# First steps of a recurrent slot stage reordered, and a bias load moved, in a four-block kernel on one core

**Profiler page.** One profiled execution on the slowest core, in us unless ns is written; L12 is line 12 of the kernel. 1 busy time (PEld: TensorE's weight loads), 2 busy tenths in 40 slices (PEclk: granted clock), 3 DMA queues, 4 the chain that ended last, 5 costly groups with the idle time before them and its releaser, 6 DMA issues.

```text
span 1230.3 us, 17204 instructions
## 1 busy us (share of the span) xinstructions
PE 1072.2 (87%) x5754; PEld 868.3 (71%) x5754; DVE 718.2 (58%) x1793; ACT 391.7 (32%) x739; POOL 351.0 (29%) x289
## 2 busy tenths in 40 slices
PE   7899889999768885899999999999997369999990
PEld 5567667577557763688888877888884269998990
DVE  5566745766636654655555554545556446676664
ACT  2122132131226641333333332433322223333330
POOL 2414153050514431011111100111243715545610
PEclk8999999999879996999999999999998689999995
DMA  9001033000165562100000000000011565546316
GB/s 337 9 0 35 0 120 106 0 1 1 62 207 166 184 206 84 35 1 1 1 1 1 1 1 1 1 1 1 18 54 63 188 199 165 165 118 205 105 52 222
DMA packets 73264, 95.81 MB, mean 78 GB/s; under 512 B 6128, under 2 KB 59632, under 8 KB 73072
## 3 DMA queue, kind: packets, MB, share of 16 engines
q1 hardware_dynamic: 58576, 65.35, 16.8%
q0 software_dynamic: 14624, 29.64, 7.6%
HBM read 66.23 MB, written 28.74 MB: 77 GB/s over the span
## 4 chain that ended last, share of the span: by engine, by line
PE 51%; DVE 14%; another core or an unknown queue 12%; issue 8%; ACT 4%; DMA 4%; SPq 4%; POOL 2%; DVEq 0%; ACTq 0%; POOLq 0%
PE PS L207 12%; PE PS L209 11%; PE PS L208 11%; PE PS L1826 6%; PE PS L1711 2%; PE PS L1799 2%; PE PS L1596 2%; PE PS L1683 2%; POOL rstd L923 1%; ACT HB L1121 1%; DMA S<-routed 1%; DVE act L686 1%; DVE hs L665 1%; PE PS L1806 1%
## 5 line engine op out<-in xcount | busy, mean ns | idle before, releaser
L923 POOL TENSOR_TENSOR rstd<-ve,minus_half 128x4 f32<-128x4 f32 x40 | 45.3, 1132 | 354.1 <-DVE ve L1183 223.0
L562 POOL DMA_INDIRECT results<-S,place_of x80 | 77.6, 970 | 197.5 <-DVE S L710 113.1
L207 PE MATMUL PS<-xt,split 128*128 128x256 f32 x312 | 90.1, 289 | 10.3 <-issue 7.2
L1826 PE MATMUL PS<-VP,HB 128*128 128x257 f32 x384 | 86.4, 383 | 4.7 <-DVE VP L1522 4.7
L209 PE MATMUL PS<-xt,split 128*128 128x256 f32 x312 | 88.9, 285 | 0.0
L208 PE MATMUL PS<-xt,split 128*128 128x256 f32 x312 | 88.8, 285 | 0.0
L1826 PEld LDWEIGHTS PS<-VP,HB 128*128 128x128 f32 x384 | 72.0, 190 | 19.5 <-DVE VP L1522 9.9
L930 POOL DMA_INDIRECT routed<-S,dest x64 | 65.2, 1019 | 58.2 <-DVE dest L1286 40.9
L635 ACT ACTIVATE act<-PS,colv 128x256 f32<-128x256 f32 x84 | 39.8, 474 | 117.3 <-PE PS L209 90.2
L207 PE MATMUL PS<-split,hs 128*128 128x256 f32 x184 | 60.7, 330 | 14.0 <-DVE hs L665 12.2
L1602 PE MATMUL PS<-ones_bf 128*128 128x512 bf16 x200 | 56.8, 437 | 16.8 <-DMA routed<-S,dest 13.7
(11 more groups left out here) (338 smaller groups left out, 2890.0 us busy)
## 6 DMA issues: line engine op xcount, KB each, us to landing
S<-routed SPq DMA_DIRECT2D x44, 264.0 KB, 2.8
HB<-results SPq DMA_DIRECT2D x16, 512.0 KB, 6.5
routed<-blank SPq DMA_DIRECT2D x20, 264.0 KB, 4.6
raw<-gate_w SPq DMA_DIRECT2D x8, 512.0 KB
raw<-up_w SPq DMA_DIRECT2D x8, 512.0 KB
raw<-down_w SPq DMA_DIRECT2D x8, 512.0 KB
X<-x SPq DMA_DIRECT2D x4, 512.0 KB
raw<-m_w SPq DMA_DIRECT2D x8, 256.0 KB
```

The source lines that it names most:

```text
L207: pe.matmul(out_, a[1], b[0], start=first, stop=False)
L562: pool.indirect_dma_start(out=results[m], out_offset=bass.IndirectOffsetOnAxis(ap=place_of[:, i, a:a + 1], axis=0), in_=moe[m].y[:, i, a], ...
L923: pool.tensor_tensor(rstd[h][:], ve[h][:], minus_half[:], ALU.pow).then_inc(sem(name), 1)
L1826: ins = pe.matmul(bank(h, j)[:, 0:D + 1], HB[h][:, m, j * P:(j + 1) * P], VP[h][:, m, 0:D + 1], start=m == 0, stop=m == TT - 1)
```

**Starting point.**

| what | us or share |
|---|---|
| median of three runs | 1231.49 (1230.3 to 1231.74) |
| profiled execution, its own time | 1232.07 |
| span of the profile | 1230.3 |
| TensorE (PE) busy | 1072.2, 87% |
| VectorE (DVE) busy | 718.2, 58% |
| ScalarE (ACT) busy | 391.7, 32% |
| GpSimd (POOL) busy | 351.0, 29% |
| chain of waits that ended last | PE 51%, DVE 14% |

**Reference program.**

```python
# x: 4 batches of 512 rows of 256
x = x + tanh(g_xattn[0]) * local_attention(layernorm(x), ctx)
x = x + tanh(g_ffn[0])   * experts0(layernorm(x))          # 8 experts, best 2 of each row

# recurrent slot attention: the slots are the normalised rows of x
slots = layernorm(x); Pn = rmsnorm(ctx, input_norm_w)
k_proj = Pn @ Wk.T;   v_proj = Pn @ Wv.T
for _ in range(3):
    sn = rmsnorm(slots, slot_norm_w)
    scores = einsum('bkd,bmd->bkm', sn @ Wq.T, k_proj) * SCALE
    attn = softmax(scores, axis=-2)
    attn = attn / (attn.sum(-1, keepdims=True) + EPS)
    slots = gru_cell(einsum('bkm,bmd->bkd', attn, v_proj), slots, wih, whh, bih, bhh)
x = x + tanh(g_xattn[1]) * slots

# second experts: up to the down bias
h = silu(xf @ gate_w[e] + gate_b[e]) * (xf @ up_w[e] + up_b[e])
y = sum_e probs[:, e] * (h @ down_w[e] + down_b[e])
x = x + tanh(g_ffn[1]) * y
```

**Patch.** In the lists of the recurrent stage, TensorE makes the second batch's keys (`kk1`) after the first scores instead of ahead of the first batch's slots, and VectorE's and ScalarE's parts of it follow. GpSimd splits the recurrent weights (`weights0`) ahead of the power for the first slots. VectorE's low part of the second turned context (`ctxT1`) comes after the first slots, and the combine of the third batch in the second half-step, after that of the fourth. The third batch's gathered rows go to `SN` instead of the place of the first batch's rows, and are loaded without waiting for the first combine; semaphores and counts follow. SyncE starts the load of the down bias ahead of the first rows of the second experts instead of behind them.

```diff
--- before.py
+++ after.py
@@ -59,20 +59,20 @@
 
 
 ORDER_C = {
-    "pe": ("ctxT0 gt0 kk0 wih0 ctxT1 kk1",
+    "pe": ("ctxT0 gt0 kk0 wih0 ctxT1",
            "0:slotT0 6:ctxT2 7:ctxT3 8:xnT0 9:xnT1 -ha 6:final0 7:final1 6:kk2 7:kk3 6:slotT2 7:slotT3 -ra 8:logits0 9:logits1 "
-           "12:final2 !6,7:ss -na 6,7:ss 8:lt0 9:lt1 !6,7:rsb !6,7:scores -za 6,7:rsb 6,7:scores -hb 6,7:-rb upd 0:slotT1 !6,7:-rb "
-           "12:xnT2 uT -nb 12:logits2 9:rank0 10:rank1 -zb 12:lt2 13:final3 13:rank2 13:xnT3 13:logits3 13:lt3 13:rank3"),
+           "12:final2 !6,7:ss -na 6,7:ss 8:lt0 9:lt1 !6,7:rsb !6,7:scores 0:kk1 -za 6,7:rsb 6,7:scores -hb 6,7:-rb upd 0:slotT1 !6,7:-rb "
+           "12:xnT2 6,7:-nb uT !6,7:-nb 12:logits2 9:rank0 10:rank1 -zb 12:lt2 13:final3 13:rank2 13:xnT3 13:logits3 13:lt3 13:rank3"),
     "act": ("ctxT0 gt0 whh0 kk0 wih0 ctxT1",
-            "=zb 0:slotT0 6:ctxT2 7:ctxT3 8:xnT0 9:xnT1 -ha 6:kk2 7:kk3 6:slotT2 7:slotT3 sq hi -ra 8:lt0 9:lt1 rs 0:kk1 -na expA expB "
+            "=zb 0:slotT0 6:ctxT2 7:ctxT3 8:xnT0 9:xnT1 -ha 6:kk2 7:kk3 6:slotT2 7:slotT3 sq hi -ra 8:lt0 9:lt1 rs -na expA expB 0:kk1 "
             "8:exp0 9:exp1 -za -hb 0:slotT1 -rb 12:xnT2 uT -nb 12:lt2 13:exp2 13:xnT3 13:lt3 13:exp3"),
-    "dve": ("ctxT0 gt0 kk0 combine0 slotsA0 slotsB0 wih0 ctxT1",
-            "=zb 0:slotT0 6:ctxT2 7:ctxT3 6:stats0 7:stats1 8:xnT0 9:xnT1 12:stats2 6:kk2 7:kk3 6:final0 7:final1 "
-            "6:slotT2 7:slotT3 lo ve 0:combine1 -ga 8:chooseA0 9:chooseA1 12:final2 maxA maxB vp 0:kk1 0:slotsA1 0:slotsB1 0:combine2 -za "
-            "1:combine3 2:ctx2 3:ctx3 4:slotsA2 4:slotsB2 5:slotsA3 5:slotsB3 8:chooseB0 9:chooseC0 9:chooseB1 10:placeB0 "
+    "dve": ("ctxT0 gt0 kk0 combine0 slotsA0 slotsB0 wih0",
+            "=zb 0:slotT0 0:ctxT1 6:ctxT2 7:ctxT3 6:stats0 7:stats1 8:xnT0 9:xnT1 12:stats2 6:kk2 7:kk3 6:final0 7:final1 "
+            "6:slotT2 7:slotT3 lo ve 0:combine1 -ga 8:chooseA0 9:chooseA1 12:final2 maxA maxB vp 0:kk1 0:slotsA1 0:slotsB1 -za "
+            "1:combine3 1:combine2 2:ctx2 3:ctx3 4:slotsA2 4:slotsB2 5:slotsA3 5:slotsB3 8:chooseB0 9:chooseC0 9:chooseB1 10:placeB0 "
             "10:chooseC1 11:placeB1 upd 0:slotT1 12:xnT2 -gb uT 9:placeA0 10:placeA1 12:chooseA2 13:chooseB2 13:stats3 13:chooseC2 13:final3 "
             "13:placeA2 13:placeB2 13:xnT3 13:chooseA3 13:chooseB3 13:chooseC3 13:placeA3 13:placeB3"),
-    "pool": ("slotsA0 weights0",
+    "pool": ("weights0 slotsA0",
              "6:final0 7:final1 ve 0:slotsA1 12:final2 -ha 10:scatA0 11:scatB0 11:scatA1 2:ctx2 3:ctx3 4:slotsA2 5:slotsA3 -hb 11:scatB1 "
              "13:final3 13:scatA2 13:scatB2 13:scatA3 13:scatB3"),
 }
@@ -281,9 +281,11 @@
         rows_of = [HB[n % 2][:, 4 * (1 - n // 2):4 * (2 - n // 2), :].rearrange("p a b -> p (a b)").rearrange("p (k j d) -> p k j d", k=2, d=D)
                    for n in range(B)]
 
-        def rows_in(m, n):
-
-            return rows_of[n if m == 1 else n % 2]
+        def rows_in(m, n, kk):
+
+            if m == 0 and n == 2:
+                return SN[kk][:]
+            return rows_of[n if m == 1 else n % 2][:, kk]
 
         def logits_sb(h):
             return HB[h][0:E, HC - 1]
@@ -861,8 +863,8 @@
             def results_in(m, n, h):
 
                 for kk in range(2):
-                    sp.dma_start(rows_in(m, n)[:, kk], results[m][(kk * B + n) * T:(kk * B + n + 1) * T].rearrange("(j p) d -> p j d", p=P))\
-                      .then_inc(sem(f"rows{h}" if m == 0 or n < 2 else f"second_in{h}"), 16)
+                    sp.dma_start(rows_in(m, n, kk), results[m][(kk * B + n) * T:(kk * B + n + 1) * T].rearrange("(j p) d -> p j d", p=P))\
+                      .then_inc(sem(f"rows{h}" if n < 2 else f"second_in{h}"), 16)
 
             moe_sp(sp, 0)
             for n, h in of_pair[0]:
@@ -871,13 +873,14 @@
                 sp.dma_start(residual(n, h)[:], x_base[0, n].rearrange("(j p) d -> p j d", p=P)).then_inc(sem(f"second_in{h}"), 16)
                 sp.dma_start(context_in(n, h)[0], ctx_in[n].rearrange("(j p) d -> p j d", p=P)).then_inc(sem(f"second_in{h}"), 16)
             for n, h in of_pair[1]:
-                sp.wait_ge(sem("combined"), n - 1)
+                if n == B - 1:
+                    sp.wait_ge(sem("combined"), 2)
                 results_in(0, n, h)
             sp.wait_ge(sem("batch_c"), B)
             for e in range(2):
                 raw_in(sp, 1, e)
+            sp.dma_start(DB[:], down_b.rearrange("e d -> (e d)").partition_broadcast(P).rearrange("p (e d) -> p e d", d=D)).then_inc(sem("cw_raw"), 16)
             first_group_in(sp, 1)
-            sp.dma_start(DB[:], down_b.rearrange("e d -> (e d)").partition_broadcast(P).rearrange("p (e d) -> p e d", d=D)).then_inc(sem("cw_raw"), 16)
             moe_sp(sp, 1)
             for pair in range(PAIRS):
                 for n, h in of_pair[pair]:
@@ -1125,8 +1128,8 @@
                     act.activation(RT[h][:, 0], banks(h, 0), ACT.Copy).then_inc(sem("uT_hi"), 1)
                 elif stage in ("ha", "hb"):
                     d = "ab".index(stage[1])
-                    if stage == "ha" and n < 2 and it == 0:
-                        act.wait_ge(sem("combined"), n + 3)
+                    if stage == "ha" and n == 1 and it == 0:
+                        act.wait_ge(sem("combined"), 3)
                     act.wait_ge(sem("gru_ps"), 4 * (C * q + d) + 1)
                     act.activation(gate_slot(h, d, 1), bank(h, 0), ACT.Identity, bias=gbias[:, 4 + d:5 + d], scale=0.5).then_inc(sem("hn_out"), 1)
                 elif stage in ("ra", "rb"):
@@ -1308,7 +1311,7 @@
             def context(n, h):
 
                 ctx_t, to = context_in(n, h)
-                dve.wait_ge(sem("context_in") if n < 2 else sem(f"second_in{h}"), 32)
+                dve.wait_ge(sem("context_in") if n < 2 else sem(f"second_in{h}"), 32 if n < 2 else 64)
                 for j in range(TT):
                     ins = dve.bn_stats(st6[h][:, j], ctx_t[:, j])
                 step(ins)
@@ -1431,19 +1434,15 @@
             def combine(m, n, h):
 
                 x_t = residual(n, h) if m == 0 else last_residual(n, h)
-                if m == 0 and n >= 2:
-                    dve.wait_ge(sem(f"second_in{h}"), 32)
-                elif m == 0:
+                if m == 0 and n < 2:
                     dve.wait_ge(sem(f"x_in{h}"), 16 * (PAIRS + 2))
-                if m == 0:
-                    dve.wait_ge(sem(f"rows{h}"), 16 * 2 * (n // 2 + 1))
-                elif n < 2:
-                    dve.wait_ge(sem(f"rows{h}"), 16 * 2 * (PAIRS + 1))
+                if n < 2:
+                    dve.wait_ge(sem(f"rows{h}"), 32 * (m + 1))
                 else:
-                    dve.wait_ge(sem(f"second_in{h}"), 32 + 16 * 2)
+                    dve.wait_ge(sem(f"second_in{h}"), 32 + 32 * (m + 1))
                 for kk in range(2):
                     for j in range(TT):
-                        ins = dve.scalar_tensor_tensor(out=x_t[:, j], in0=rows_in(m, n)[:, kk, j], scalar=share[m][:, n, j, kk:kk + 1],
+                        ins = dve.scalar_tensor_tensor(out=x_t[:, j], in0=rows_in(m, n, kk)[:, j], scalar=share[m][:, n, j, kk:kk + 1],
                                                        in1=x_t[:, j], op0=ALU.mult, op1=ALU.add)
                         if kk == 1 and j == TT - 1:
                             ins.then_inc(sem("combined"), 1)
@@ -1471,7 +1470,7 @@
                 elif stage == "combine":
                     combine(0, n, h)
                 elif stage == "slotsA":
-                    dve.wait_ge(sem("combined"), n + 1)
+                    dve.wait_ge(sem("combined"), n + 1 if n < 2 else B)
                     spread(h, residual(n, h), 1e-5)
                 elif stage == "slotsB":
                     if n < 2:
```

**Estimate beforehand.** TensorE was taken to stand still or work ahead of the path at the starts of the recurrent and second expert stages, both on the chain: 1231.5 - 14.3 - 10.5 = 1206.7, rounded to 1207 us, range 1200 to 1215.

**Outcome.** The kernel now needs 2.4% less time.

| | before | after |
|---|---|---|
| median, us | 1231.62 (1230.3 to 1233.13) | 1202.57 (1200.36 to 1203.75) |
| profiled execution, span, us | 1230.3 | 1198.5 |
| TensorE busy | 1072.2, 87% | 1063.6, 89% |

The ratio is 0.9762 (95% interval 0.9743 to 0.978): 29 us faster, 27 to 32 by the interval. Forecast were 24.8 us less, 1207 us with a range of 1200 to 1215. So the time lies in the range, and the gain is larger than the forecast.

The account below looks back on a forecast made before the run.

Parts of the forecast that it names:

- 14.3 us at the start of the recurrent stage: Start of the recurrent stage: slots' turn starts 15.8 us earlier, less about 1 us and 0.5 us; net gain 14.3 us.
- 10.5 us at the start of the second experts: Start of the second expert stage: bias loaded ahead of the first rows ends TensorE's 9.60 us idle; 10.5 us with slow clock.
- The slot operations get 3.0 us shorter: First batch's slots on VectorE: four operations take about 1.4 instead of 4.42 us with GpSimd's split ahead; 3.0 us less.
- The turn of the slots starts as soon as they are ready: TensorE, first batch's slots: fillers move into the wait for the slots, turn starts near 466 instead of 481.81, 15.8 us earlier.
- The keys overfill the first softmax wait by about 1 us: TensorE, first softmax wait: the second batch's keys' product moves there and overfills it by about 1 us.
- The third batch's combine costs 0.5 us: Second half-step: the third batch's combine, twice 1.67 us, moves in; 0.5 us allowed against the gain.
- The slower rival: TensorE, restarted with less filling, gets half its clock over 52 us of work: 1259 us; chance of slower 0.02.

**Why the prediction held, and what it left out.**

The forecast named two gains, 14.3 us at the start of the recurrent stage and 10.5 us at the start of the second experts, 1207 us in all. The kernel took 1202.57: the direction and the range held, both named gains were there, and a third one was missed. With the missed edit taken back, which is the change that the forecast had priced, the kernel took 1206.6 us. That this is so close is in part luck, as errors of opposite sign in the first gain offset each other (below).

**Main cause of the outcome.** Three waits of TensorE went or got shorter, and all of them stood in the chain that ended last.

- *Start of the recurrent stage, 14.7 us.* TensorE made the second batch's keys, and fillers (matmuls that only fill a wait) behind them, ahead of turning (transposing) the first batch's slots, though those slots were ready long before (VectorE's last slot operation ended near 469.0 us, the turn started at 481.81). A half-step is one iteration of one batch, and its root step is VectorE's short operation on the slots' sums of squares. From the first combine of expert results to the root step of the second half-step three kernels with the old start took 63.8 to 65.9 us (mean 64.9), three with the new one 50.1 to 50.2. With the keys alone moved behind the first scores it took 54.6, 10.2 less than that mean, and the kernel came to 1223.87 us instead of 1232.08. With the weight split alone moved it took 60.4, 4.4 less. So the order on TensorE is most of it. No run moved the third batch's combine alone.
- *Bias of the second experts, 11.6 us.* VectorE waited for a load that SyncE had queued behind the first rows. With that load alone moved ahead the kernel took 1220.92 us instead of 1232.08; with it alone put back into the changed kernel 1212.67 instead of 1202.57. From the first rows to the end it is 248.3 to 251.1 us in five kernels with the load behind, and 237.9 to 238.2 in three with it ahead. VectorE first reads the bias at 1002.8 us in the trace of before, though it waited for it until 994.2 ahead of its first expert; whether moving this wait nearer to the use would do as well, no run shows.
- *Half-steps 6 and 7, about 5.5 us, not forecast.* See the step that was missed.

Point by point:

- *The slot operations get 3.0 us shorter once GpSimd's split is out of their way.* Right: 4.42 to 1.38 us. The trace of before shows how: of the four equal operations (durations min/median/max in ns), one took 3451 and the others 402 to 404.

```profile
L1195 DVE TENSOR_SCALAR S<-X,mv,rstd x4: 402/404/3451, 464.6 to 468.6; 128x256 f32<-128x256 f32 x4
```

  GpSimd's split ran from 464.47 to 467.87, and the long operation ended about there: VectorE was stopped for one whole GpSimd instruction, not slowed over four. The Trainium skill, "SBUF — State Buffer", section "SBUF: two separate sides", says that GpSimd and a VectorE operation in a two-port mode, or with two SBUF inputs, share a pair of ports under an exclusive lock: whichever starts first has it for its whole instruction, and the other fully blocks. The times of this trace agree, with 3451 ns for the blocked operation and 404 for the ones behind it; in which mode the operation ran, no row shows.

- *The turn of the slots starts as soon as they are ready.* Right. In the changed kernel it started 8.1 us after the first combine (467.35 less 459.25). In the kernel before it was 23.9, but 22.5 and 23.0 in two other traces with the old start, so the 15.8 us that the forecast took are 15.0 against the mean of the three. One reading of the forecast was off: the keys' product had waited not for VectorE's part of the keys but for its part of the turned context, which stood behind the slot operations and a weight split in VectorE's list.

- *The keys overfill the first softmax wait by about 1 us.* Right: the keys and twelve fillers ended at 490.07, and VectorE had the values ready at 488.92, so 1.15 us.

- *The third batch's combine costs 0.5 us in the second half-step.* Wrong in sign. There it cost nothing that can be seen: it ends at 529.78, 0.58 us after the update product, but TensorE had the rest of a gate product to do until 531.99 anyway. And it had been a cost where it stood before, which the forecast left out: in the kernel before the first update product ended at 510.17 us and VectorE, still in that combine, took it up at 511.95; in the changed kernel it took it up at once. That is 1.8 us gained.

- *The slower rival: TensorE, restarted with less filling, is granted half its clock for 52 us of work.* It came in small. Behind the earlier turn the lower level lasted until about 478 us, and the 16 matmuls of the first sums of squares took 3.54 us in the changed kernel; the slower clock stood there in the trace of before too, but with only the gate's product of half-steps 6 and 7 moved they took 1.94:

```profile
472.00:475.50 3.50, 3.50 (x17) 3.50 (x18) 1.21 (x2) 0.00 (x0) 0.00 (x0) 0.50 0.00 0
```

```profile
487.05 1.94 PE L1799 MATMUL PS<-ones,S 128*128 128x1 f32 x16 [3.33 <-DVE HTS L1490]
```

  From the turn to the first root step it is 6.2 to 7.8 us in three traces with the old start and 8.0 to 8.2 in three with the new one, so about 1.2 us are lost there. The terms as measured, 15.0 less 1.15 and 1.2, and 1.8 more, make 14.5 us beside the 14.7 of the stretch.

- *The bias: 10.5 us.* Right in kind, 1.1 us too small. TensorE's gap of 9.60 us went, and with it the lower clock behind the gap: in the changed kernel the clock is granted at 1.00 from 961 us on, with the load put back at 0.83 for 13.5 us behind the gap. The forecast had left 0.9 us for that clock; in the trace of before it was 0.89 over the 13.5 us behind the gap, with the load put back 0.83, which is an estimated 1.5 to 2.3 us.

- *The step that was missed: a third reordering.* The sum had no term for one edit in the list of TensorE. In half-steps 6 and 7 the second half of the new gate's product now stands ahead of the turned updates. TensorE waits for VectorE's updates ahead of turning them; here is the turn of half-step 7, with the wait in brackets, first of the kernel before, then of the changed one:

```profile
768.25 1.61 PE L1596 MATMUL PS<-ident,SN 128*128 128x128 f32 x8 [2.16 <-DVE SN L1531]
```

```profile
750.83 1.09 PE L1595 MATMUL PS<-ident,SN 128*128 128x128 f32 x8 [0.76 <-DVE SN L1530]
```

  These are TensorE's stretches from the last score of half-step 7 to the turned updates, in the same order (us, TensorE busy and matmuls, weight loads, VectorE, ScalarE, GpSimd, granted clock, then the DMA engines' share and GB/s):

```profile
754.50:768.20 13.70, 11.31 (x50) 9.02 (x49) 6.57 (x18) 3.51 (x9) 0.00 (x0) 1.00 0.01 2
```

```profile
737.10:750.80 13.70, 12.70 (x56) 10.15 (x55) 6.58 (x18) 3.50 (x9) 0.00 (x0) 1.00 0.01 2
```

  The length is the same, but six more matmuls, 1.4 us of work, lie inside the wait for VectorE's updates. That is 1.38 us in each of the two half-steps, 2.8 us. Two executions with the same number of stretches at the lower clock, one each, bear this out: 80.16 us for the two half-steps in the old order, 77.42 in the new one, 2.7 us apart. What is beyond it comes from the clock. Before, half-step 7 began at the lower level, and so did its turned updates; after, neither did:

```profile
743.70:750.70 7.00, 7.00 (x28) 5.83 (x29) 1.63 (x4) 1.21 (x2) 1.73 (x2) 0.76 0.00 0
...
768.20:775.10 6.90, 6.85 (x28) 5.74 (x29) 2.41 (x3) 1.75 (x2) 1.14 (x1) 0.75 0.00 0
```

```profile
727.90:734.90 7.00, 7.00 (x36) 5.84 (x36) 2.59 (x5) 1.21 (x2) 2.69 (x2) 1.00 0.00 1
...
750.80:754.70 3.90, 3.87 (x22) 3.29 (x23) 2.49 (x3) 1.64 (x2) 1.03 (x1) 1.00 0.00 0
```

  Together the two half-steps took 80.2 to 83.4 us in five executions with the old order and 75.9 to 77.4 in three with the new one, 5.5 us apart in the mean. With this product alone moved the kernel took 1227.01 us instead of 1232.08 (3.6 to 8.3 us); with it alone put back, 1206.6 instead of 1202.57.

  At the turned updates of half-step 7 the lower clock stood in four of five executions with the old order, behind a wait of 2.16 us, and in none of three with the new one, behind 0.76. In the fifth of the old order it was at 1.00 behind the same 2.16 us, so the wait alone does not settle it. The Trainium skill, "TensorE: Matmul & The Clock Gate", section "HAM oscillation — how this bites in real kernels", describes how waits between bursts of matmuls bring the clock down, so that the next burst starts slow. This case agrees most plainly where only the keys were moved: behind TensorE's wait of 7.70 us for the slots the clock was at 0.50. At the start of a half-step it is less plain: TensorE is busy for 9.82 of the 10 us before it, with transposes and matmuls of one column among its work, and the clock falls in some executions and stays in others, with either order. Whether the new order keeps the clock up, at the turned updates and at the start of half-step 7, or three executions fell well, stays open; the 2.7 us of the fill do not hang on it.

The three gains add up to 31.8 us by the mean stretches, which is also the difference of the two profiled spans; the median times show 29, with 27 to 32 by the interval.

**What to carry to other kernels.**

Work that an engine does ahead of time belongs into a wait on the chain, not in front of the operand that the chain waits for: list what the first dependent step needs, and put everything else behind it, loads in a queue included. An instruction of one engine that stops another engine should not stand beside it on the path: moving GpSimd's 3.4 us instruction by one place, into a wait of GpSimd, freed VectorE for 3 us. And price every edit of a diff: a single word moved in a list was worth about 5 us here, a sixth of the gain.

**What the runs showed of the hardware.**

Executions of one and the same order of work differ by stretches at a lower granted clock: 7 us at 0.76 instead of 1.00 cost about 1.6 us. Half-steps 6 and 7 in the old order had one to three of them (80.2, 81.8 and 83.3 us), in the new order none or one (75.9 and 77.4 us). The start of the recurrent stage moved by up to 7 us between traces (first combine at 455.54 to 462.51); why, no run shows. Marks within one trace told the parts apart where the times of whole executions could not.
